# Attention over a graph's edges: scores, softmax and weighted sums from three passes over the edges to one

**Profile.** The page is one execution under the profiler, slowest core; times in us unless marked ns, Lnnn a source line. Parts: engine busy times, 40 slices in busy tenths (PEclk is TensorE's granted clock), DMA queues, the critical chain, the costliest instruction groups (busy, mean ns, idle before and its releaser), DMA issues. The chain is left out here.

```text
span 9466.6 us, 110159 instructions
## 1 busy us (share of the span) xinstructions
PE 5945.8 (63%) x23316; PEld 3538.1 (37%) x23317; DVE 3830.9 (40%) x8727; ACT 1999.1 (21%) x4637; POOL 4954.5 (52%) x5115
## 2 busy tenths in 40 slices
PE   7899999899997224444444444699944444444443
PEld 4455555555554112233223233344423333333332
DVE  4444444444444464444444444433322222222223
ACT  2222222222222000000000000144422222222222
POOL 1455555555555146666666666300066666666665
PEclk9899999999997556666666666799966666666666
DMA  2344444444443423333333333344433333333333
GB/s 97 106 116 118 116 114 116 116 116 115 115 116 109 89 73 85 87 84 86 87 85 86 86 87 87 104 140 140 140 88 84 83 87 85 85 87 84 85 85 100
DMA packets 691770, 939.92 MB, mean 99 GB/s; under 512 B 226834, under 2 KB 528376, under 8 KB 691736
## 3 DMA queue, kind: packets, MB, share of 16 engines
q0 software_dynamic: 241968, 668.07, 25.5%
q1 hardware_dynamic: 449768, 271.47, 10.6%
HBM read 807.92 MB, written 129.46 MB: 99 GB/s over the span
## 5 line engine op out<-in xcount | busy, mean ns | idle before, releaser
L776 POOL DMA_INDIRECT k_rows<-k_d,idx x1664 | 1576.9, 948 | 1308.1 <-DVE prod L915 858.8
L1172 POOL DMA_INDIRECT v_rows<-v_d,v_idx x1664 | 1675.9, 1007 | 961.1 <-issue 540.8
L1172 POOL DMA_INDIRECT m_rows<-msg_d,m_idx x1664 | 1597.6, 960 | 1000.3 <-issue 518.0
L1211 PE MATMUL v_sums<-v_rows,v_oh 128*128 128x264 f32 x3328 | 1239.0, 523 | 1394.5 <-issue 876.9
L1211 PE MATMUL m_sums<-m_rows,m_oh 128*128 128x256 f32 x3328 | 1135.9, 504 | 1446.5 <-issue 770.2
L1211 PEld LDWEIGHTS v_sums<-v_rows,v_oh 128*128 128x128 f32 x3328 | 785.2, 254 | 1848.1 <-issue 1622.2
L1211 PEld LDWEIGHTS m_sums<-m_rows,m_oh 128*128 128x128 f32 x3328 | 800.8, 252 | 1781.8 <-issue 1146.9
L1541 ACT ACTIVATE m_rows<-m_rows,t_norm 128x256 f32<-128x256 f32 x1664 | 754.3, 500 | 1826.9 <-DMA m_rows<-msg_d,m_idx 1690.8
L915 DVE TENSOR_TENSOR prod<-p_q,k_rows 128x512 f32<-128x512 f32 x832 | 575.5, 692 | 1380.4 <-DMA v_d<-vo 661.0
L1236 DVE TENSOR_TENSOR agg<-agg,m_sums 128x256 f32 x832 | 350.5, 421 | 1600.0 <-issue 1119.2
L851 PE MATMUL p_hid<-efT,w1s 64*128 64x512 f32 x1568 | 924.8, 671 | 116.2 <-ACT efT L788 111.1
(11 more groups left out here) (154 smaller groups left out, 3619.7 us busy)
## 6 DMA issues: line engine op xcount, KB each, us to landing
msg_d<-msg SPq DMA_DIRECT2D x196, 512.0 KB, 2.9
dsts<-dstrow_d SPq DMA_DIRECT2D x418, 128.0 KB
ef_raw<-in_edge_attr_dram SPq DMA_DIRECT2D x195, 256.0 KB
k_rows<-k_d,idx POOLq DMA_INDIRECT x1664
v_rows<-v_d,v_idx POOLq DMA_INDIRECT x1664
m_rows<-msg_d,m_idx POOLq DMA_INDIRECT x1664
pen<-newseg_d SPq DMA_DIRECT2D x128, 98.0 KB
v_idx<-t_src SPq DMA_DIRECT2D x416, 2.0 KB
```

The costliest lines, as they stand in the source:

```text
L776: pool.indirect_dma_start(rows[:, u, k, :], None, k_d[:, :], bass.IndirectOffsetOnAxis(idx[:, u, k:k + 1], 0)).then_inc(gathered[u], 16)
L1172: pool.indirect_dma_start(rows[:, u, k, :], None, table[:, :], bass.IndirectOffsetOnAxis(idx[:, u // 2, c:c + 1], 0)).then_inc(gathered[u] ...
L1211: last = nc.tensor.matmul(sums[u % BANKS][:, 0:width], onehot[:, u % HOTS, k, :], rows[:, u, k, :], start=(k == 0), stop=(k == 1))
```

**Starting point.**

| | us |
|---|---|
| median of 3 runs | 9463.2 (9458.52 to 9494.41) |
| the profiled execution, its own time | 9468.46 |
| its span in the trace | 9466.6 |

**Reference program.**

```python
N, E, D, H, FE = (6250, 200000, 256, 8, 64); HD = D // H
Q, K, V = h @ Wq, h @ Wk, h @ Wv                     # h = relu(layernorm(x))
score = einsum('ehd,ehd->eh', Q[dst], K[src]) / sqrt(HD)
score = score + relu(efeat @ W1 + b1) @ W2 + b2
m = segment_max(score, dst)
ex = exp(score - m[dst])
alpha = ex / segment_sum(ex, dst)[dst]
out = segment_sum(alpha * V[src], dst) @ Wo + bo
# second layer: messages (h @ weight[r]) * gate, gathered by relation and source, summed by destination
```

**Change tried.** One stage, `attend`, takes the place of the three. A node's key and value stand in one row of 520 floats, so that a step has two gathers in all and not four. The softmax maximum is kept as a running one: after every 8 steps (a chunk) TensorE turns the chunk's scores into 64 rows, VectorE scans them forwards and backwards, a short chain on one partition joins the chunk's maxima with those carried over from the chunk ahead, and the one node whose edges cross the border has its sums in `att` rescaled. The value rows of a step are weighed 11 steps after its scores, and summed a step later. The queries stay in f32 (two matmuls a step, not six in bf16). The selectors and the one-hots are made by ScalarE, as relu(1 - |a - b|), and no longer by VectorE. The MLP's output lies at partitions 0, 32, 64 and 96 for the four groups. The tables of penalties that the scans use are prepared in `edge_tables` and kept in HBM, with the indices and edge weights; `edge_sums` is left for the messages alone.

```diff
@@ build
-        with ExitStack() as sums_ctx:
-            with nc.sbuf_tensor("scores", [P, COLS, H], F32) as scores:
-                with nc.sbuf_tensor("q3", [P, BLOCKS, 3, D], BF16) as q3:
-                    node_projections(nc, t, q3, scores, x, wq, wk, wv, k_d, v_d)
-                    edge_scores(nc, t, q3, scores, edge_attr, w1, b1, w2, b2, k_d, mlp_d, dstrow_d)
-                softmax_numerators(nc, t, scores, newseg_d, mlp_d)
-
-                att = sums_ctx.enter_context(nc.sbuf_tensor("att", [P, BLOCKS, H, HD1], F32, side="right"))
-                weighted_sums(nc, t, scores, att, v_d)
+        t["one"] = sb("t_one", [P, 1])
+        edge_tables(nc, t, src, dst, edge_type, edge_weight, dstrow_d, pens_d, line_d, src_d, rel_d, norm_d)
+        with ExitStack() as att_ctx:
+            att = att_ctx.enter_context(nc.sbuf_tensor("att", [P, BLOCKS, H, HD1], F32, side="right"))
+            with nc.sbuf_tensor("q", [P, BLOCKS, D], F32) as q:
+                node_projections(nc, t, q, att, x, wq, wk, wv, kv_d)
+                attend(nc, t, q, att, edge_attr, w1, b1, w2, b2, kv_d, mlp_d, dstrow_d, pens_d, line_d, src_d)
             with nc.sbuf_tensor("x1", [P, BLOCKS, D], F32) as x1:
@@ node_projections
-                    nc.scalar.activation(q3[:, bass.ds(n, 1), 0, :].rearrange("p a d -> p (a d)"), qq[s][:, 0:D], ACT.Copy,
-                                         scale=HD ** -0.5).then_inc(q0_ready, 1)
+                    nc.scalar.activation(q[:, bass.ds(n, 1), :].rearrange("p a d -> p (a d)"), qq[s][:, 0:D], ACT.Copy,
+                                         scale=HD ** -0.5)
...
@@ edge_scores, softmax_numerators and weighted_sums leave; attend takes their place
+SLOTS = 2 * R
+LATE = R + 3
+PICKS = 4
+HOTS2 = 2
+PASSES = STEPS // SLOTS
...
+            def load_chunk(c, quads):
+                sp.wait_ge(mlp_stored, 16 * U * quads)
+                if not first(c):
+                    sp.wait_ge(score_done, c)
+                for r in range(R):
+                    g = group_of(nc, sp, t, R * c + r)
+                    sp.dma_start(emlp[r * H:(r + 1) * H, :], mlp_d[bass.ds(H * g, H), :]).then_inc(emlp_in, 16)
...
+                    for k in range(2):
+                        c = 2 * (u % R) + k
+                        pool.indirect_dma_start(rows[:, u, k, :], None, kv_d[:, :],
+                                                bass.IndirectOffsetOnAxis(idx[:, half, c:c + 1], 0)).then_inc(gathered[u], 16)
...
+            def measure(s, u, n):
+                if u % 2 == 0:
+                    act.wait_ge(dsts_in[u // 2], 16 * (n + 1))
+                if not first(s):
+                    act.wait_ge(pick_ready, s)
+                nc.scalar.activation(far_node[:, :], dsts[:, u, :], ACT.Abs, scale=-1.0, bias=t["node"][:, 0:1]).then_inc(far_ready, 1)
+            def pick(s, u):
+                act.wait_ge(far_ready, s + 1)
+                if not (isinstance(s, int) and s < PICKS):
+                    act.wait_ge(q_done, s + 1 - PICKS)
+                nc.scalar.activation(pickT[:, u, :], far_node[:, :], ACT.Relu, scale=-1.0,
+                                     bias=t["one"][:, 0:1]).then_inc(pick_ready, 1)
+            def measure_dst(s):
+                if not first(s):
+                    act.wait_ge(hot_ready, s)
+                for k in range(2):
+                    nc.scalar.activation(far_dst[:, k, :], t["iota"][:, :], ACT.Abs, scale=-1.0,
+                                         bias=t["dst"][:, bass.ds(2 * s + k, 1)]).then_inc(fard_ready, 1)
+            def hot(s, x):
+                act.wait_ge(fard_ready, 2 * s + 2)
+                if not (isinstance(s, int) and s < HOTS2):
+                    act.wait_ge(summed, s + 1 - HOTS2)
+                nc.scalar.activation(onehot[:, x, :, :], far_dst[:, :, :], ACT.Relu, scale=-1.0,
+                                     bias=t["one"][:, 0:1]).then_inc(hot_ready, 1)
+            def weights(c, x):
+                act.wait_ge(drop_turned, c + 1)
+                if not first(c):
+                    act.wait_ge(scaled, c)
+                nc.scalar.activation(scale[:, :], p_scale, ACT.Exp).then_inc(scale_ready, 1)
+                if not (isinstance(c, int) and c < 2):
+                    act.wait_ge(weighed, R * (c - 1))
+                nc.scalar.activation(wgt[:, x, :, :, :].rearrange("p k r h -> p k (r h)"),
+                                     p_back.rearrange("p (k e) -> p k e", k=2), ACT.Exp).then_inc(wgt_ready, 1)
...
+            def mlp_out(m, half):
+                if half == 0 and not first(m):
+                    pe.wait_ge(mlp_taken, m)
+                pe.wait_ge(hid_ready[half], 2 * m + 2)
+                for k in range(2):
+                    for g in range(U):
+                        last = nc.tensor.matmul(p_mlp[g * Q32:(g + 1) * Q32, k * P:(k + 1) * P], w2s[:, half, :],
+                                                hid[:, k, g, :], start=(half == 0 and k == 0), stop=(half == 1),
+                                                skip_group_check=True)
+                if half == 1:
                     last.then_inc(mlp_done, 1)
+            def select(s, u):
+                b = block_of(nc, pe, t, s)
+                pe.wait_ge(pick_ready, s + 1)
+                if not (isinstance(s, int) and s < 2):
+                    pe.wait_ge(prod_done, s - 1)
+                for k in range(2):
+                    last = nc.tensor.matmul(p_q[u % 2][:, k * D:(k + 1) * D], pickT[:, u % PICKS, k * P:(k + 1) * P],
+                                            q[:, bass.ds(b, 1), :], start=True, stop=True)
+                last.then_inc(q_done, 1)
+            def score(c, x):
+                pe.wait_ge(emlp_in, 16 * R * (c + 1))
+                hold(pe, dots_done, R * (c + 1), pe_go)
+                if not first(c):
+                    hold(pe, wgt_ready, c, pe_go)
+                for k in range(2):
+                    nc.tensor.matmul(p_score[:, k::2], dots[:, x, k, :, :].rearrange("p r h -> p (r h)"), t["ident"][:, :],
+                                     start=(k == 0), stop=False, skip_group_check=True)
+                nc.tensor.matmul(p_score, t["ident"][0:RH, 0:RH], emlp[:, :], start=False, stop=True,
+                                 skip_group_check=True).then_inc(score_done, 1)
+            def up(c):
+                hold(pe, top_done, c + 1, pe_go)
+                nc.tensor.transpose(p_line[:, 0:RH], top[:, 0:1], t["ident"][0:RH, 0:RH])
+                nc.tensor.transpose(p_line[:, RH:2 * RH], top[:, GE - 1:GE], t["ident"][0:RH, 0:RH]).then_inc(line_up, 1)
+            def down(c):
+                hold(pe, line_done, c + 1, pe_go)
+                nc.tensor.transpose(p_ends[:, 0:1], before[:, :], t["ident"][0:1, 0:1])
+                nc.tensor.transpose(p_ends[:, 1:2], after[:, :], t["ident"][0:1, 0:1])
+                nc.tensor.matmul(p_scale, first_node[:, :], fall[:, :], start=True, stop=True).then_inc(line_down, 1)
+            def turn_drop(c):
+                hold(pe, drop_done, c + 1, pe_go)
+                for k in range(2):
+                    last = nc.tensor.transpose(p_back[:, k * RH:(k + 1) * RH], fwd[:, k::2], t["ident"][0:RH, 0:RH])
+                last.then_inc(drop_turned, 1)
+            def add_up(s, u):
+                pe.wait_ge(hot_ready, s + 1)
+                pe.wait_ge(weighed, s + 1)
+                if not (isinstance(s, int) and s < 2):
+                    pe.wait_ge(added, s - 1)
+                for k in range(2):
+                    last = nc.tensor.matmul(sums[u % 2][:, 0:KV - D], onehot[:, u % HOTS2, k, :], rows[:, u % SLOTS, k, D:KV],
+                                            start=(k == 0), stop=(k == 1))
+                last.then_inc(summed, 1)
+            def body(i):
+                for u in range(SLOTS):
+                    s = SLOTS * i + u
+                    m = U * i + u // U
+                    c = 2 * i + u // R - 1
+                    if is_step(s + 1):
+                        select(s + 1, u + 1)
+                    if is_chunk(c) and u % R < 4:
+                        if u % R == 0:
+                            score(c, (u // R - 1) % 2)
+                        elif u % R == 1:
+                            up(c)
+                        elif u % R == 2:
+                            down(c)
+                        else:
+                            turn_drop(c)
+                    if is_quad(m + 1):
+                        if u % U == 0:
+                            hidden(m + 1, 0)
+                        elif u % U == 1:
+                            mlp_out(m + 1, 0)
+                            hidden(m + 1, 1)
+                        elif u % U == 2:
+                            mlp_out(m + 1, 1)
+                    if u % U == 2 and is_quad(m + 2):
+                        turn_ef(m + 2)
+                    if is_step(s - LATE - 1):
+                        add_up(s - LATE - 1, u - LATE - 1)
...
```

(180 more changed lines are left out.)

766 lines of the change are left out of this document (314 added, 452 removed).

**Estimate beforehand.** The prediction took TensorE to bound the new stage: 3813 us of work at a busy share of 0.89 gives 4290, with extras about 4480 in place of 5796 us, so 8150 us for the kernel, between 7500 and 8850.

**After the run.** New time over old: 0.7828, so faster.

The changed kernel takes 7422.33 us (median of 8 runs, 7403.94 to 7430.76) against 9474.37 us for the kernel before (8 runs). The ratio is 0.7828, with a 95% interval of 0.7812 to 0.7845: 2052 us less.

The account below looks back on a forecast made before the run.

Parts of the forecast that it names:

- TensorE sets the pace of the scores stage: Scores window of the kernel before: TensorE sets its pace, 2569 us busy of 2891, at a clock of 0.90.
- A whole pass of gathers leaves: Three windows of 5796 us: one whole pass of gathers goes, listed with the softmax window and a wait, without own price.
- its sum for the new stage: New single stage: TensorE's work adds up to 3813 us, about 4290 us at the first window's busy share of 0.89.
- 1793 us for the MLP: TensorE in the new stage: MLP work kept from the first window's 2569 us after taking off 776 us of bf16 selectors.
- value sums and selectors: TensorE in the new stage: value sums cost about 895 us at clock 0.90, f32 selectors as much again.
- the turns of the chunks: TensorE in the new stage: the turns of 104 chunks cost 230 us, an estimate.
- The extras of 190 us: Added to the stage's 4290 us: about 90 for longer tables and pipeline drain, 100 for waits at chunks.
- Longer tables ahead: Tables prepared ahead of the stage get longer; with the pipeline's drain this adds about 90 us.
- the drain: Emptying the new stage's pipeline, 12 steps deep; with longer tables ahead it adds about 90 us.
- the wait at each chunk: New stage: each chunk's single wait for its weights, over four engines, may add 100 to 300 us; 100 counted.
- The rival of the forecast: New stage: waits across engines hold TensorE at clock 0.65, stage 5930 us, kernel about 9690 us; slower given 0.08.

**Why the time fell, and why the forecast was too high.**

**The main cause of the gain is that half the gathers leave.** With everything else of the change in place but key and value rows in two tables, four gathers a step and not two, the kernel took 9071.09 us (0.957 of before, interval 0.954 to 0.959); with the shared row it took 7422.33. So all else of the change, the joined passes among it, gained some 400 us, and 1649 of the 2052 us hang on 1664 gathers fewer, at the same bytes. The instruction on GpSimd takes 0.95 us (median) for rows of 256, 264 and 520 floats alike. The Trainium skill, "Perfetto Trace Analysis", section "DMA Instruction — SWDGE (GPSIMD)", says that such a record ends when the descriptors are written, and not when the data have arrived; a duration that stays the same when the row doubles agrees with that.

How a gather comes to cost that much is only in part shown. The three stages with rows of 256 or 264 floats took 1.74, 1.58 and 1.63 us a gather (2891 and 2633 us for 1664 in the passes before, 5427 us for 3328 with four gathers in one stage), though GpSimd's instructions and the 0.30 us between them fill only 72, 83 and 79% of these stages. The change takes 2.26 us a gather (3767 us for 1664), so other waits set its time. Four gathers a step are also twice as many pieces of half the size, and they were tried only with gathers that run at most three steps ahead and with SyncE's order as it is, under which ScalarE's wait for destination rows grew from 714 to 1014 us. No run separates these.

**"TensorE sets the pace of the scores stage", the forecast's reading of 2569 busy us of 2891, was wrong.** With the MLP's matmuls laid side by side in the kernel before, TensorE lost 692 us of work in that stage and the stage 51 us (2840 us). A ring of eight steps of key rows in place of four, on top of it, gave nothing (9379 us against 9358, one run each). That a busy engine fills a stage does not show that it sets its length.

**"A whole pass of gathers leaves" was right**, and so was the direction. It stood in the forecast as one item among several and had no price; by the run with four gathers it was about four fifths of the gain.

**The step of the forecast that failed is its sum for the new stage: 3813 us of TensorE work at a busy share of 0.89, 4290 us. Its largest term, 1793 us for the MLP, was mis-sized.** The stage took 3767 us with 2948 us of TensorE work, at the clock of 0.90 that the forecast assumed. The MLP measured 932 us there: 515 for the hidden layer, 270 for the output and 146 for turning the edge features. The change lays the matmuls of the first two side by side: two hidden-layer matmuls of 64 rows run at a time, and four output matmuls of 32 columns, where the kernel before took 925 and 903 us. The diff showed the new places of the output, but the forecast kept the old price. The Trainium skill, "TensorEngine Tiling (Array Packing)", section "Key Properties", says that different tiles of the array can run matmuls in parallel; the trace agrees, with 515 and 270 us. The other terms were too low: value sums and selectors, put at 895 us each, took 1068 and 933, and the turns of the chunks, put at 230, took 329. These groups overlap by 313 us, which a sum of groups can't show. At a share of 0.89 the 2948 us would have made a stage of 3310 us; the share was 0.78. Too much work and too high a share thus cancelled in part.

The run with the MLP's matmuls one after another again, as the forecast priced them, splits the miss. Its stage took 3925 us, with TensorE busy for 3525 us, a share of 0.90 as forecast. It is 365 us under the 4290, since its clock was 0.95 and not 0.90, and since its groups, which add up to 3895 us, overlap. Laying the matmuls side by side saved 577 us of TensorE work against that version, and the stage kept 158 of them, since TensorE then waits for other things.

**The extras of 190 us did not come on top.** Longer tables ahead were forecast, but the first window is 253 us and not 256; the drain and the wait at each chunk lie inside the 3925 us. A loss at each chunk there was, but in SyncE's queue, as said below.

So 365, 158 and 190 make 713 of the 728 us between the forecast of 8150 us and the result.

**What paces the change now is not one engine.** TensorE is busy 0.78 of the stage. The largest loss that a run took away is SyncE's order: destination rows for the selectors stood behind 24 other transfers in each chunk, and issuing them from ScalarE's queue instead took the kernel from 7422 to 7078 us. The selectors and one-hots moved to ScalarE are worth about 50 us (7470 with VectorE making them), the side-by-side MLP 133 us (7555 without).

**The rival of the forecast**, that TensorE starves and falls to a clock of 0.65, so that the kernel takes 9690 us, did not happen: the clock of the stage is 0.90. With four gathers a step it was 0.77, and the kernel took 9071 us.

**Left open**: why a gather costs a pass 1.6 us where its issue takes 1.25. With four gathers VectorE and ScalarE wait without a named releaser while GpSimd issues in bursts, and go on soon after. It isn't the reads of block numbers into registers: without these the unnamed wait ahead of VectorE's addition was 1378 us against 1460 (one run). Which hand-over is late was not found, nor whether gathers that run further ahead would help.

**What to carry to other kernels.**

Give a pass of indirect gathers a price by their number, and not by their bytes alone; rows that are gathered by the same index belong in one table. The time that a pass took for one gather, 1.6 to 1.7 us here, does not carry over when the gathers get fewer: 1664 of them would make 2700 us, and the new stage took 3767. A busy share of 0.89 isn't proof that the engine paces: shorten its work alone and see whether the stage follows. Before an old price is carried into a sum, look in the diff whether the work still runs in the same way. When stages are joined, look at the one queue that now carries all small transfers.

**What the runs showed of the hardware that was not expected.**

- One gather of 128 rows kept GpSimd for 0.95 us (median) with rows of 1,024, 1,056 or 2,080 bytes.
- Doubling the gathers at the same bytes lowered the mean DMA share of the stage from 0.57 to 0.39 while the stage grew from 3767 to 5427 us: the DMA engines were not what was full.
- Matmuls in different rows or columns of the array overlapped: the 16 records of eight output matmuls of 128 columns took 0.64 us side by side, and 2.2 us one after another (863 us for 392 such lots). That freed 577 us of TensorE work and 133 us of the kernel.
